# Attention heads of a Mamba and MoE-attention layer on Trainium2: the rope's sum moved to GpSimd, V computed one block of queries later

## The edit

Three things are done. The rope's sum is an addition of GpSimd instead of VectorE, which makes the products of chunk i + 2 right behind the sum of chunk i. V tiles are made 24 tiles into the count: block 0 makes the last eight of pair 0, and each pair's last eight fall in its own first block, so that 29 blocks hold V tiles and the code ahead of the first block has 24 instead of 32. The wait for a pair's V stands ahead of the outputs instead of ahead of the scores.

```diff
--- before.py
+++ after.py
@@ -565,21 +565,32 @@
     g3 = lambda ap: ap.rearrange("p (a e) -> p a e", e=8)
     gb = lambda o: bass.AP(gm[:].tensor, gm[:].offset + o, [gm[:].ap[0], [1, 128], [0, 8]])
 
-    def pv_at(jj, qc, st, kind):
+    def pv_at(j, qc, st, kind):
+        if j >= 7:
+            return 376 + st
         if qc < 2:
-            return 48 * jj + qc * 16 + 2 * st + kind
-        return 48 * jj + 32 + (qc - 2) * 8 + st
-    v_pos = lambda hd, st: hd * 12 + st if st < 12 else 24 + hd * 4 + st - 12
-    pv0_v = lambda hd, st: hd * 12 + st if st < 12 else 24 + hd * 4 + st
+            return 48 * j + qc * 16 + 2 * st + kind + 40
+        return 48 * j + 32 + (qc - 2) * 8 + st + 40
+    v_pos = lambda hd, st: hd * 12 + st if st < 12 else 20 + st - 12
+    pv0_v = lambda hd, st: hd * 12 + st if st < 12 else 32 + st - 12
     CC0 = (0, 1, 2, 4, 5, 6, 3, 7)
 
     def pv_prep(i, kind):
         jj, pos = i // 8, i % 8
         if jj == 0:
-            return 24 + 2 * pos + kind if pos < 6 else 32 + 2 * pos + kind
-        return pv_at(jj, (2 * pos + kind) // 8, (2 * pos + kind) % 8, 1)
+            return 20 + 2 * pos + kind if pos < 6 else 24 + 2 * pos + kind
+        return pv_at(jj - 1, (2 * pos + kind) // 8, (2 * pos + kind) % 8, 1)
     cc_at = lambda i: CC0[i % 8] if i < 8 else i % 8
-    head_done = lambda hd: 48 if hd < 2 else pv_at(hd // 2, 1 if hd % 2 == 0 else 3, 7, 0) + 1
+
+    def v_at(j, qc, s):
+        vt = 8 * (j * 4 + qc) + s + 24
+        return vt // 32, vt % 32
+
+    def head_done(hd):
+        if hd == 0:
+            return pv0_v(0, 15) + 1
+        b = (16 * hd + 15 - 24) // 8
+        return pv_at(b // 4, b % 4, 7, 0) + 1
 
     def wv_load(gp, hd):
         if hd >= 3:
@@ -904,7 +915,7 @@
                 last = t.matmul(bank(m % 4), wqk_sb[:, (m % 4) * 1024 + k * 128:(m % 4) * 1024 + (k + 1) * 128],
                                 srcT(k)[:, 1536:2048], start=(k == 0), stop=(k == 7))
             last.then_inc(sem["mq"], 1)
-        for st in range(12):
+        for st in range(8):
             v_tile0(1, st)
         t.wait_ge(sem["mtk"], 8)
         for hf in range(2):
@@ -1490,38 +1501,54 @@
         gp.wait_ge(sem["mqe"], 16)
         gp.wait_ge(sem["mc"], 80)
         gp.wait_ge(sem["srs1"], 128)
+
+        def rq_make(i):
+            cc = cc_at(i)
+            x = prep_tile(i // 8, cc)[:, (cc % 4) * 512:(cc % 4 + 1) * 512]
+            if i >= 2:
+                gp.wait_ge(sem["hrp"], i - 1)
+            gp.tensor_tensor(rq_c[:, (i % 2) * 512:(i % 2 + 1) * 512], x,
+                             rope_c[:, (cc % 4) * 512:(cc % 4 + 1) * 512],
+                             op=OP.mult).then_inc(sem["hgq"], 1)
+            if i >= 2:
+                gp.wait_ge(sem["hpv"], pv_prep(i - 2, 1) + 1)
+            gp.tensor_tensor(rq_q[:, (i % 2) * 512:(i % 2 + 1) * 512], x, x,
+                             op=OP.mult).then_inc(sem["hgs"], 1)
+
+        rq_make(0)
+        rq_make(1)
         for jj in range(NJ):
             for pos in range(8):
                 i = jj * 8 + pos
                 cc = cc_at(i)
-                x = prep_tile(jj, cc)[:, (cc % 4) * 512:(cc % 4 + 1) * 512]
-                if i >= 2:
-                    gp.wait_ge(sem["hrp"], i - 1)
-                gp.tensor_tensor(rq_c[:, (i % 2) * 512:(i % 2 + 1) * 512], x,
-                                 rope_c[:, (cc % 4) * 512:(cc % 4 + 1) * 512],
-                                 op=OP.mult).then_inc(sem["hgq"], 1)
-                if i >= 2:
-                    gp.wait_ge(sem["hpv"], pv_prep(i - 2, 1) + 1)
-                gp.tensor_tensor(rq_q[:, (i % 2) * 512:(i % 2 + 1) * 512], x, x,
-                                 op=OP.mult).then_inc(sem["hgs"], 1)
-            for hd in (2 * jj + 3, 2 * jj + 4):
-                if hd < 16:
+                gp.wait_ge(sem["hpd"], pv_prep(i, 0) + 1)
+                gp.wait_ge(sem["hgq"], i + 1)
+                gp.wait_ge(sem["hgs"], i + 1)
+                gp.tensor_tensor(prep_tile(jj, cc)[:, (cc % 4) * 512:(cc % 4 + 1) * 512],
+                                 rq_c[:, (i % 2) * 512:(i % 2 + 1) * 512], rq_s[:],
+                                 op=OP.add).then_inc(sem["hrp"], 1)
+                if i + 2 < 8 * NJ:
+                    rq_make(i + 2)
+            for hd in (2 * jj + 2, 2 * jj + 3):
+                if 3 <= hd < 16:
                     wv_load(gp, hd)
 
     @block.tensor
     def _(t):
-        def v_tile(jj, qc, s):
-            vt = qc * 8 + s
+        def v_tile(j, qc, s, k0, k1):
+            jj, vt = v_at(j, qc, s)
             hd, st = 2 * jj + vt // 16, vt % 16
-            n = pv_at(jj, qc, s, 0)
-            t.wait_ge(sem["hpd"], n - 1)
-            t.wait_ge(sem[f"wv{hd % 3}"], 16 * (hd // 3 + 1))
-            for k in range(8):
+            n = pv_at(j, qc, s, 0)
+            if k0 == 0:
+                t.wait_ge(sem["hpd"], n - 1)
+                t.wait_ge(sem[f"wv{hd % 3}"], 16 * (hd // 3 + 1))
+            for k in range(k0, k1):
                 last = t.matmul(psV[:, (n % 2) * 512:(n % 2 + 1) * 512],
                                 srcT(k)[:, st * 128:(st + 1) * 128],
                                 wv_sb[:, (hd % 3) * 4096 + k * 512:(hd % 3) * 4096 + (k + 1) * 512],
                                 start=(k == 0), stop=(k == 7))
-            last.then_inc(sem["hpv"], 1)
+            if k1 == 8:
+                last.then_inc(sem["hpv"], 1)
 
         def prep(i, kind):
             jj, cc = i // 8, cc_at(i)
@@ -1558,6 +1585,7 @@
 
         def attn_v(j, qc):
             b = j * 4 + qc
+            t.wait_ge(sem["hvr"], 32 * (j + 1))
             t.wait_ge(sem["hex"], 16 * (b + 1))
             if b >= 1:
                 t.wait_ge(sem["ho"], b)
@@ -1587,24 +1615,22 @@
         for i in range(6):
             prep(i, 0)
             prep(i, 1)
-        for hd in range(2):
-            for st in range(12, 16):
-                v_tile0(hd, st)
+        for st in range(12, 16):
+            v_tile0(0, st)
         for i in (6, 7):
             prep(i, 0)
             prep(i, 1)
         t.wait_ge(sem["mgoe"], 2)
         for j in range(NJ):
             t.wait_ge(sem["hrp"], 8 * (j + 1))
-            t.wait_ge(sem["hvr"], 32 * (j + 1))
             for qc in range(4):
                 for s in range(8):
                     scores(j, qc, 2 * s)
                     scores(j, qc, 2 * s + 1)
-                    if j + 1 < NJ:
-                        v_tile(j + 1, qc, s)
-                        if qc < 2:
-                            prep((j + 1) * 8 + qc * 4 + s // 2, s % 2)
+                    if j * 4 + qc < 29:
+                        v_tile(j, qc, s, 0, 8)
+                    if j + 1 < NJ and qc < 2:
+                        prep((j + 1) * 8 + qc * 4 + s // 2, s % 2)
                     if s == 1 and j * 4 + qc >= 1:
                         attn_v((j * 4 + qc - 1) // 4, (qc - 1) % 4)
                     if s == 2 and j * 4 + qc >= 1:
@@ -1653,10 +1679,10 @@
 
     @block.vector
     def _(v):
-        def v_gate(jj, qc, s):
-            vt = qc * 8 + s
+        def v_gate(j, qc, s):
+            jj, vt = v_at(j, qc, s)
             hd, st = 2 * jj + vt // 16, vt % 16
-            n = pv_at(jj, qc, s, 0)
+            n = pv_at(j, qc, s, 0)
             v.wait_ge(sem["hpv"], n + 1)
             if jj * 32 + vt >= 1:
                 v.wait_ge(sem["hvr"], jj * 32 + vt)
@@ -1680,11 +1706,6 @@
                     v.wait_ge(sem["hrp"], i)
                 v.tensor_tensor(rq_s[:], ps, rope_s[:, (cc % 4) * 512:(cc % 4 + 1) * 512],
                                 op=OP.mult).then_inc(sem["hpd"], 1)
-                v.wait_ge(sem["hpd"], n + 1)
-                v.wait_ge(sem["hgs"], i + 1)
-                v.tensor_tensor(prep_tile(jj, cc)[:, (cc % 4) * 512:(cc % 4 + 1) * 512],
-                                rq_c[:, (i % 2) * 512:(i % 2 + 1) * 512], rq_s[:],
-                                op=OP.add).then_inc(sem["hrp"], 1)
             else:
                 v.tensor_reduce(mxq[:, cc:cc + 1], ps, axis=AX.X, op=OP.max).then_inc(sem["hpd"], 1)
 
@@ -1736,9 +1757,8 @@
         for i in range(6):
             prep(i, 0)
             prep(i, 1)
-        for hd in range(2):
-            for st in range(12, 16):
-                v_gate0(hd, st)
+        for st in range(12, 16):
+            v_gate0(0, st)
         for i in (6, 7):
             prep(i, 0)
             prep(i, 1)
@@ -1750,8 +1770,9 @@
             for qc in range(4):
                 b = j * 4 + qc
                 for s in range(8):
+                    if b < 29:
+                        v_gate(j, qc, s)
                     if j + 1 < NJ:
-                        v_gate(j + 1, qc, s)
                         if qc < 2:
                             prep((j + 1) * 8 + qc * 4 + s // 2, s % 2)
                         if qc == 2 and s == 0:
```

## The computation

```python
def _rope(x):
    ...
    x1, x2 = (xr[..., :half], xr[..., half:])
    xr = jnp.concatenate([x1 * cos - x2 * sin, x1 * sin + x2 * cos], -1)
    return jnp.concatenate([xr, xp], -1)

def _moe_attn(x, Wq, Wk, Wv, Wo, Wsel_v, Wsel_o):
    q = _rope(jnp.einsum('bsd,hdp->bhsp', x, Wq))
    k = _rope(jnp.einsum('bsd,hdp->bhsp', x, Wk))
    gv = _gate(x, Wsel_v)
    v = jnp.einsum('bsd,bhse,hedp->bhsp', x, gv, Wv)
    att = jax.nn.softmax(jnp.einsum('bhsp,bhtp->bhst', q, k) / np.sqrt(P), axis=-1)
    o = jnp.einsum('bhst,bhtp->bhsp', att, v)
    go = _gate(x, Wsel_o)
    return jnp.einsum('bhsp,bhse,hepd->bsd', o, go, Wo)
```

## Where the time went without the edit

| | |
|---|---|
| time, median of 3 runs | 3793.73 us (3780.64 to 4027.06) |
| the profiled execution | 3786.27 us |
| its span, slowest core | 3784.8 us |
| spans of the eight cores | 3732.4 to 3784.8 us |

### Profiler output for the unedited kernel

The page is one execution under the profiler, slowest core; times in us unless marked ns, Lnnn a source line. Parts: engine busy times, 40 slices in busy tenths (PEclk is TensorE's granted clock), DMA queues, the critical chain, the costliest instruction groups (busy, mean ns, idle before and its releaser), DMA issues.

```text
span 3784.8 us, 56198 instructions; the slowest of 8 cores (3732.4 to 3784.8 us)
## 1 busy us (share of the span) xinstructions
PE 3002.2 (79%) x18368; PEld 1399.1 (37%) x18368; DVE 2390.7 (63%) x2057; ACT 1896.8 (50%) x2787; POOL 1463.1 (39%) x1121
## 2 busy tenths in 40 slices
PE   3846665667667777776899999999778988999998
PEld 2323332334333434443333333333233443444443
DVE  3979997999899999985555555555113133212333
ACT  5446675777677778863166666666620000022211
POOL 0118896779788988980212211111000000001111
PEclk8977787889888988998899999999889999999999
DMA  4321125663765464323111102100368688854431
GB/s 109 67 46 40 34 41 110 149 157 87 135 154 150 94 126 142 109 70 97 47 26 23 22 13 45 23 12 1 73 134 129 127 141 146 180 157 123 123 106 39
DMA packets 199087, 341.66 MB, mean 90 GB/s; under 512 B 14068, under 2 KB 121336, under 8 KB 196888
## 3 DMA queue, kind: packets, MB, share of 16 engines
q1 hardware_dynamic: 170536, 248.02, 28.2%
q0 software_dynamic: 28272, 90.06, 13.1%
HBM read 384.16 MB, written 67.90 MB: 119 GB/s over the span
## 4 chain that ended last, share of the span: by engine, by line
PE 35%; DVE 20%; issue 14%; DMA 14%; ACT 10%; POOL 4%; SPq 2%; DVEq 0%; ACTq 0%; POOLq 0%
DVE hb L987 9%; DMA g_ring<-go_d 8%; PE ps L1520 8%; PE ps L1990 6%; PE ps L1966 6%; ACT da L1189 4%; PE ps L1567 3%; DMA ew<-woutb 3%; POOL hc L1294 3%; ACT att L1645 3%; DVE caccB L412 2%; DVE vgt L1665 2%; PE ps L1553 2%; PE ps L1577 2%; PE ps L651 1%
## 5 line engine op out<-in xcount | busy, mean ns | idle before, releaser
L987 DVE TENSOR_TENSOR_SCAN hb<-da,tk,ps 128x1024 f16<-128x1024 f32 x512 | 1161.9, 2325 | 55.4 <-PE ps L659 46.2
L1294 POOL TENSOR_TENSOR hc<-hb,cb_sb 128x1024 f16<-128x1024 f16 x512 | 1088.9, 2131 | 84.8 <-DVE hb L987 42.5
L1189 ACT ACTIVATE da<-dtD,c_A 128x511 f32<-128x511 f32 x1024 | 676.7, 713 | 298.5 <-DVE hb L987 297.6
L1645 ACT ACTIVATE att<-ps,nbias 128x1024 bf16<-128x1024 f32 x512 | 538.3, 1111 | 305.0 <-PE ps L1553 304.4
L651 PE MATMUL ps<-diag,uT 128*128 128x128 bf16 x4096 | 358.5, 238 | 327.0 <-DVE hb L987 324.4
L651 PEld LDWEIGHTS ps<-diag,uT 128*128 128x128 bf16 x4096 | 286.5, 107 | 560.6 <-issue 536.5
L1520 PE MATMUL ps<-wv_sb,act_a 128*128 128x512 bf16 x1792 | 426.5, 381 | 38.6 <-DVE vgt L1665 36.3
L672 PE MATMUL ps<-hc,c_id 128*128 128x512 f16 x1024 | 346.9, 424 | 59.7 <-POOL hc L1294 59.5
L2057 DVE TENSOR_TENSOR o<-xc_a,g_ring 128x4096 bf16<-128x4096 bf16 x30 | 68.7, 2291 | 348.4 <-DMA g_ring<-go_d 329.9
L1665 DVE TENSOR_TENSOR vgt<-ps,gv_tm 128x512 bf16<-128x512 f32 x224 | 154.7, 690 | 200.9 <-PE ps L1520 198.3
L1520 PEld LDWEIGHTS ps<-wv_sb,act_a 128*128 128x128 bf16 x1792 | 158.3, 97 | 280.6 <-issue 122.7
(11 more groups left out here) (222 smaller groups left out, 4334.8 us busy)
## 6 DMA issues: line engine op xcount, KB each, us to landing
ew<-woutb SPq DMA_DIRECT2D x192, 256.0 KB, 5.4
g_ring<-go_d SPq DMA_DIRECT2D x64, 512.0 KB, 23.8
wo_ring<-wob SPq DMA_DIRECT2D x16, 2048.0 KB, 27.8
w_ring<-w1b SPq DMA_DIRECT2D x64, 512.0 KB, 4.4
wz<-wzb SPq DMA_DIRECT2D x64, 256.0 KB, 3.1
wob<-wo POOLq DMA_DIRECT2D x16, 1024.0 KB, 9.1
wv_sb<-wv POOLq DMA_DIRECT2D x16, 1024.0 KB, 9.9
ew<-wqkb SPq DMA_DIRECT2D x46, 256.0 KB, 3.7
```

The source lines that it names most:

```text
L987: v.tensor_tensor_scan(hb[:, (g % NHB) * 1024:(g % NHB + 1) * 1024], da[:, (g % NDA) * 1024:(g % NDA + 1) * 1024], psx(g), zcol[:, 0:1], o ...
L1189: last = s.activation(da[:, o + 1:o + 512], dtD[:, (di % 2) * TW + 1:(di % 2) * TW + 512], AF.Exp, scale=c_A[:, n:n + 1])
L1294: gp.tensor_tensor(hc[:, (g % NHC) * 1024:(g % NHC + 1) * 1024], hb[:, (g % NHB) * 1024:(g % NHB + 1) * 1024], cb_sb[:, p * 1024:(p + 1) * ...
L1645: s.activation(att[:, (n % RING) * 1024:(n % RING + 1) * 1024], psS[:, (n % 2) * 1024:(n % 2 + 1) * 1024], AF.Exp, bias=nbias[:, j:j + 1], ...
```

## Measured

The kernel now needs 0.67% less time.

| | before | after |
|---|---|---|
| time, median | 3786.34 us (20 runs) | 3830.01 us (20 runs) |
| lowest run | 3772.34 us | 3747.67 us |
| ratio of undisturbed runs | | 0.9933 (0.9904 to 0.9963) |
| span of the slowest core, profiled execution | 3784.8 us | 3762.5 us |

In many runs of after one die showed a lower granted clock, which lifts its median; the ratio leaves such runs out. It means 25 us less, with an interval of 14 to 36 us. The forecast was 28 us less.

What follows compares the result with a forecast made beforehand. TensorE was taken to set the pace in attention while V tiles run, so its waits count. Gains of 13 + 12 + 6 less 3 make 28 us, from 3787 to 3759 us; range 3735 to 3780 us.

Steps and rivals of the forecast that it cites:

- The pair's start: At each pair's start, scores wait 13.4 us in seven waits for the last V sum; moving the wait gains 12 us.
- The preparation blocks: After the normalization, V's wait for the gate product falls from 0.81 to about 0.36 us; 14 blocks gain 6 us.
- In front of the first scores: Ahead of the first scores, eight V tiles (15 us) go and the rope's sums on GpSimd lose 2: 13 us gained.
- Four tiles less in the run of 96 matmuls: Ahead of the first scores, four of twelve V tiles leave a run of 20.88 us: 7.0 us.
- the four tiles taken from the run of 64 matmuls: Ahead of the first scores, four of eight V tiles leave a run of 16.29 us: 8.1 us.
- the loss to the slower engine: Rope chunks need 3.4 us on GpSimd against VectorE's 2.85; the first six and last two chunks lose 2 us.
- The late tiles: One late block gets eight V tiles and grows from 23.90 to about 26.1 us or more, costing 3 us.
- The feared contention: In preparation steps, GpSimd's fp32 sums delay VectorE's gate product: 112 x 0.7 = 78 us, giving 3837 us; chance 0.02.

## Afterwards

### Why the prediction was right, and where a step of it missed

The forecast was 28 us less than a level of 3787 us. The ratio of 0.9933 is 25 us less. The change touches two stretches: the way from GpSimd's first rope product to the first exponential, and attention from there to the end of the last exponential. In the traces both together became 942.8 - 915.2 = 27.6 us shorter (medians of the eight cores).

**The main cause is two moves of like size.** Taking the wait for a pair's V away from the pair's first scores gave 14 us: with this line alone moved, the stretches went from 942.8 to 928.6 us. Making V tiles later gave 13 us, all of it ahead of the first exponential: with later tiles and the moved wait but the sum on VectorE the two stretches took 915.5 us, 13.1 less than with the moved wait alone. The rope's sum on GpSimd gave nothing: 0.2 us alone, and 0.3 us on top of the rest.

**The pair's start (12 us forecast, 14 measured).** The forecast read 13.4 us in seven waits of the scores for a V sum in the trace before. In the changed kernel's trace that wait has vanished and the last block of each pair has gone from 28.10 to 26.12 us with TensorE's busy time unchanged at 25.4 us: 7 x 1.98 = 13.9 us. With the wait put back into the changed kernel the block took 28.10 us again and the seven waits of 13.4 us returned. The stretch fell by as much as the waits had summed to (13.8 us with this line alone moved): TensorE is busy for 25.4 of 26.1 us in such a block, and nothing later takes the gain back. Moving the V tiles was not needed for this gain.

**The preparation blocks (6 us forecast, 6.3 measured).** VectorE was relieved of 0.69 us four times in each preparation block, and only one wait of TensorE in each block got shorter: the V tile behind the normalization waited 0.81 us for its gate product before and 0.36 us after. A second preparation block went from 29.49 to 29.05 us. The other waits of about 0.36 us stay, since the V tile needs the PSUM bank whose gate product starts only when the tile before is finished: TensorE's end of one tile, 0.69 us of VectorE and the way back are the loop, and the rope's sum is not in it. Over the thirteen preparation blocks behind block 0 the medians fell by 6.3 us. The forecast counted fourteen; block 0 has no normalization in it. And 5.4 us of the 6.3 are the sum's engine: with the sum back on VectorE the thirteen blocks were that much longer. The other 0.9 us came with the sum on VectorE too, mostly in two blocks that had been 0.6 us longer than their like, and no run says why.

**In front of the first scores (13 us forecast, 9.1 measured): this step missed.** The way from GpSimd's first rope product to the first exponential fell from 61.5 to 50.2 us, 11.3 us, and block 0 gave 2.2 us of it back. Four tiles less in the run of 96 matmuls came out, 6.9 us (20.88 to 13.98) against 7.0. Two other terms were mis-sized.

The first is the four tiles taken from the run of 64 matmuls. They were counted at its mean, 2.04 us a tile, 8.1 us; the run shrank from 16.29 to 9.99 us, 6.3 us. The slow tiles are the first two of the run, and these stayed. Ahead of the run TensorE was busy for 3.73 of 9.45 us before and for 3.50 of 11.42 us after, both at a granted clock of 0.50, its lower level of 1.2 GHz. The first tile ran at 0.50 too and took 3.75 us up to its gate product, the second took 2.35 us at 0.80, and from the third on, at 1.00 or 2.4 GHz (1870.55 to 1880.74 us of the trace), the gate products came 1.73 us apart. The tiles that went were four of these, 6.9 us, and the second tile became 0.6 us slower (2.98 us at a granted clock of 0.63).

The second is the loss to the slower engine, put at 2 us. It was 2.0 + 2.2 = 4.2 us: the way to the first exponential, and block 0, each measured by moving the sum back to VectorE alone. GpSimd's sum took 1.265 us where 1.16 was assumed from its product, so that a chunk took 3.52 us and not 3.4. And the forecast looked at the sums only. Ahead of the first exponential two chains must end: the sums that the scores need, and the maximum, logarithm and square root that give the bias. Before, TensorE began the scores 3.6 us ahead of the first exponential and had a V tile nearly done by then; after, the scores waited 3.75 us for GpSimd's last sum and began 1.0 us ahead of it. That work moved into block 0, which went from 23.2 to 25.3 us, and with the sum back on VectorE to 23.2 again. The granted clock in block 0 also fell, from 1.00 to 0.91; how the 2.2 us divide between the later start and the clock was not tried.

**The late tiles (3 us forecast, 2 measured).** The last pair's first block (block 28), which now holds V tiles, grew from 23.3 to 26.1 us, and the one behind it, now the first without V, took 22.2 us instead of 23.9. The last four blocks together went from 94.6 to 96.5 us.

The errors cancelled: 9.1 + 13.9 + 6.3 - 1.9 = 27.4 us, against 13 + 12 + 6 - 3 = 28. That the total came so near is luck: the term in front was 4 us too large, the three others were 3 us too small together.

**The feared contention did not come.** The forecast's way to a slower kernel, 78 us at a chance of 0.02, was that GpSimd's fp32 sums would slow VectorE's gate product. On each core 56 gate products overlapped such a sum, and each took 690 to 693 ns; the mean of all was 690 ns before and 692 ns after. The rope's product with the sine took 681 ns in both, and GpSimd's sum 1257 to 1269 ns in all 64 cases on one core. What had been slow, at 1.48 us instead of 0.69, was VectorE's own sum while a square of GpSimd ran beside it. The Trainium skill, "SBUF — State Buffer", section "SBUF: two separate sides", says that VectorE and GpSimd share a port pair as an exclusive lock, which an operation of VectorE with two SBUF inputs takes against a GpSimd operation that reads SBUF. The traces agree on which operation is slow: it was the one with two SBUF inputs, begun 0.10 us behind a square of GpSimd and ended 0.54 us behind the square's end, and those that remain beside GpSimd in a preparation chunk take at most one input from SBUF.

So the sum's engine is a draw: once attention runs, GpSimd has time to spare and taking 0.69 us off VectorE four times a block buys 0.44 us, while in front of the first block GpSimd is the chain.

### What to carry to other kernels

Where one engine is busy for 97% of a block, look for the waits of that engine and put each wait at the operation that reads the data, not at the start of the loop that contains it: one moved line gave as much here as a re-timing of 232 tiles. Taking work off an engine beside it is worth only what it shortens in the loop that the busy engine waits for; 0.69 us four times in a block gave 0.44 us. A run's mean is a poor price for the part that is cut off, when the slow instructions are at the start of the run: here the run's mean was 2.04 us a tile and its last tiles 1.73.

### What the runs showed of the hardware that was not expected

- A GpSimd addition of two fp32 tiles (128x512, bf16 out) took 1265 ns, its product of a bf16 and an fp32 tile 1162 ns and its square of a bf16 tile 1039 ns. VectorE's same addition took 691 ns, so GpSimd needs 1.83 times as long. The Trainium skill, "GPSIMD Engine Reference", section "Elementwise — side-by-side cycle accounting", has 1.96 for an fp32 addition of 2,048 columns; this shape, with a bf16 result, comes out nearby.
- VectorE's addition with both inputs in SBUF took 1.48 us in each of the five chunks in which it met a square of GpSimd, and 0.69 us otherwise, also once when it overlapped GpSimd issuing a DMA.
- The first block without V tiles is faster than those behind it (22.15 against 24.1 us in after). Its granted clock on core 0 was 0.77, that of the next two 0.64. No run tried this on its own.
